# The last row group whole instead of in halves, and one TensorE loop for all four groups

### Which function is being tuned?

```python
w = w_in @ W_ft + b_ft            # (1024, 5128) @ (5128, 128)
b = b_in @ W_ft + b_ft
l0 = us * concatenate([w, b]) + them * concatenate([b, w])
l0 = clip(l0, 0, 1)               # (1024, 256)
l1 = clip(l0 @ W1 + b1, 0, 1)     # 32 wide
l2 = clip(l1 @ W2 + b2, 0, 1)     # 32 wide
return l2 @ Wo + bo               # (1024, 1)
```

### What does the change do?

The fourth group is streamed, cast and multiplied like the others, with 512 columns a tile; its pieces shrink to two tiles and then to single tiles at the end. A unit is two tiles, and the last two units of every group are one tile each (21 units). The unit buffers are seven instead of five. PE has one loop over all four groups; in each round it runs the small layers of the group before, and in the first round on tiles that GpSimd has filled with zeros. Their places in the round move from units 5, 9, 13 to 7, 11, 15 (of two tiles). The mix of the fourth group covers 512 columns and comes after its last multiplication. The transfer of the second group's last two parts is one, and the biases are loaded earlier.

```diff
-BUFFERS = 5
+BUFFERS = 7
-CUTS = (0, 8, 16, 24, 32, 40, 48, 56, 62, 67, 71, 74, 76, 78, 79, 80)
+CUTS = (0, 4, 8, 12, 16, 20, 24, 28, 32, 34, 36, 38, 39, 40)
-HEAD_AT = (6, 9, 12)
-CLIP_AFTER = (9, 11, 17)
-MIX_AFTER = (3, 5)
-HALF_MIX_AFTER = (13, 15)
+UNIT_CUTS = tuple(range(0, TILES - 1, UT)) + (TILES - 1, TILES)
+UNIT_TILES = list(zip(UNIT_CUTS, UNIT_CUTS[1:]))
+HEAD_AT = (7, 11, 15)
+CLIP_AFTER = (10, 14, 18)
+LAST_MIX_AFTER = (3, 5)
...
+WHOLE_PARTS = PARTS[:-2] + [(PART_CUTS[-3], PART_CUTS[-1])]
...
-            for r in range(1, FULL):
-                for c, (a, b) in enumerate(PARTS):
+            for r in range(1, LAST):
+                for c, (a, b) in enumerate(PARTS if r == LAST - 1 else WHOLE_PARTS):
...
-                tiles_free(FULL, -(-b // 2))
-                sp.dma_start(x_ring[:, HC * a:HC * b],
-                             x_last[:, HC * a:HC * b]).then_inc(piece_landed[k], 16)
+                tiles_free(LAST, b)
+                sp.dma_start(x_ring[:, GC * a:GC * b],
+                             x_main[LAST, :, a:b].rearrange("p t n -> p (t n)")).then_inc(piece_landed[k], 16)
...
+            nc.gpsimd.memset(l0[:, :, :], 0.0).then_inc(l0_ready, 1)
+            nc.gpsimd.memset(l1[:, :], 0.0).then_inc(l1_ready, 1)
+            nc.gpsimd.memset(l2[:, :], 0.0).then_inc(l2_ready, 1)
...
-            for u in range(UNITS):
-                if u % (WT // UT) == 0:
-                    pe.wait_ge(w_split, 2 * (u // (WT // UT)) + 2)
-                multiply(ft[:, 0], u, u % BUFFERS, UT * u, UT, GC, u == UNITS - 1)
             pe.wait_ge(ones_set, 3)
             pe.wait_ge(biases_landed, 16)
             pe.wait_ge(blocks_set, 2 * Q)
-            with pe.Fori(1, FULL) as r:
-                for u in range(UNITS):
-                    multiply(ft[:, r], UNITS * r + u, u % BUFFERS, UT * u, UT, GC, u == UNITS - 1)
-                    if u in (5, 9, 13):
-                        add_bias((u - 5) // 4)
-                        layer((u - 5) // 4, r - 1, r)
-
-            for j, (a, b, _) in enumerate(HALF_UNITS):
-                h = a // TILES
-                multiply(half_bank(h), UNITS * FULL + j, j % BUFFERS, a - h * TILES, b - a, HC, b % TILES == 0)
-                if j in HEAD_AT:
-                    add_bias(HEAD_AT.index(j))
-                    layer(HEAD_AT.index(j), FULL - 1, FULL)
+            with pe.Fori(0, GROUPS) as r:
+                for u, (a, _) in enumerate(UNIT_TILES):
+                    if a % WT == 0:
+                        pe.wait_ge(w_split, 2 * (a // WT) + 2)
+                    multiply(ft[:, r], len(UNIT_TILES) * r + u, u % BUFFERS, u)
+                    if u in HEAD_AT:
+                        add_bias(HEAD_AT.index(u))
+                        layer(HEAD_AT.index(u), r)
...
-            dve.wait_ge(unit_used, UNITS * FULL + len(HALF_UNITS))
+            for u, (a, b) in enumerate(UNIT_TILES):
+                for k, (begin, end) in enumerate(PIECES):
+                    if begin < b and a < end:
+                        dve.wait_ge(piece_landed[k], 16)
+                convert(len(UNIT_TILES) * LAST + u, u % BUFFERS, GC * a, GC * b)
+                of_group_before(LAST - 1, u, LAST_MIX_AFTER)
+            dve.wait_ge(unit_used, len(UNIT_TILES) * GROUPS)
             for i in range(4):
-                mix(i, FULL + 1, half_bank(1), FULL * GR + HR, HR, HR)
+                mix(i, LAST, LAST)
```

More of the change, by code:

```diff
@@ L30 @@
 GROUPS = ROWS // GR
-FULL = GROUPS - 1
+LAST = GROUPS - 1
 HR = GR // 2
-HC = GC // 2
 TILES = FEATS // P
@@ L39 @@
 UNIT = UT * GC
-UNITS = TILES // UT
-BUFFERS = 5
+BUFFERS = 7
 HIGH_BITS = 0xFFFFF000
 WT = 4
-MIXES = FULL + 2
-CUTS = (0, 8, 16, 24, 32, 40, 48, 56, 62, 67, 71, 74, 76, 78, 79, 80)
+CUTS = (0, 4, 8, 12, 16, 20, 24, 28, 32, 34, 36, 38, 39, 40)
 PIECES = list(zip(CUTS, CUTS[1:]))
[L54 to L65, removed]
-HEAD_AT = (6, 9, 12)
-CLIP_AFTER = (9, 11, 17)
-MIX_AFTER = (3, 5)
-HALF_MIX_AFTER = (13, 15)
+UNIT_CUTS = tuple(range(0, TILES - 1, UT)) + (TILES - 1, TILES)
[3 more added lines that the diff above has]
+LAST_MIX_AFTER = (3, 5)
 Q = P // L2
@@ L86, with build @@
 PARTS = list(zip(PART_CUTS, PART_CUTS[1:]))
-CHECKS = len(FIRST) + (FULL - 1) * len(PARTS) + len(PIECES)
+WHOLE_PARTS = PARTS[:-2] + [(PART_CUTS[-3], PART_CUTS[-1])]
+CHECKS = len(FIRST) + (LAST - 1) * len(PARTS) + len(PIECES)
 W_CUTS = (0, 8, 40)
 W_FIRST = list(zip(W_CUTS, W_CUTS[1:]))
-def build(nc, x_main, x_last, x_rem, w_main, small, biases, sides, out):
+def build(nc, x_main, x_rem, w_main, small, biases, sides, out):
     with ExitStack() as ctx:
@@ L102, in build @@
         w_sb = sb("w_sb", [P, TILES, L1])
-        w_cut = sb("w_cut", [P, 2, WT * L1])
         w_high = sb("w_high", [P, TILES, L1], F32R)
@@ L119, in build @@
         ut = sb("ut", [P, 2, ROWS])
-        by_us = sb("by_us", [P, GC])
-        by_them = sb("by_them", [P, GC])
+        by_side = sb("by_side", [P, 2, GC])
+        w_cut = by_side
         mixed = sb("mixed", [P, GC])
@@ L126, in build @@
         y_sb = sb("y_sb", [Q, ROWS // Q])
-        ft = ctx.enter_context(nc.psum_tensor("ft", [P, MIXES, GC], F32))
+        ft = ctx.enter_context(nc.psum_tensor("ft", [P, GROUPS, GC], F32))
         bc = ctx.enter_context(nc.psum_tensor("bc", [P, 3, 512], F32))
@@ L136, in head_sums @@
             return bc[0:(P, P, Q)[i], i, 0:GR // Q]
-        def half_bank(h):
-            return ft[:, FULL + h, 0:HC]
         x_landed = [sem(f"x_landed{c}") for c in range(len(PARTS))]
@@ L177, in tiles_free @@
             def tiles_free(r, end):
-                sp.wait_ge(converted, UNITS * (r - 1) + -(-end // UT))
+                sp.wait_ge(converted, len(UNIT_TILES) * (r - 1) + sum(a < end for a, _ in UNIT_TILES))
                 if r == 1:
@@ L206, in _ @@
             with sp.If(general != 0):
-                halves = x_last.rearrange("p (h t n) -> p h t n", h=2, n=HC)
                 for c in range(SLOTS):
@@ L211, in _ @@
                                      x_main[0, :, T * c + a:T * c + a + T // 2]).then_inc(again_landed[c], 16)
-                with sp.Fori(1, FULL) as g:
+                with sp.Fori(1, GROUPS) as g:
                     for c in range(SLOTS):
@@ L217, in _ @@
                                          x_main[g, :, T * c + a:T * c + a + T // 2]).then_inc(again_landed[c], 16)
[L218 to L222, removed]
                 sp.wait_ge(y_ready, 2 * GROUPS)
@@ L244, in _ @@
             act.dma_start(small_sb[:, :], small).then_inc(small_landed, 16)
+            act.dma_start(bias_sb[:, :], biases).then_inc(biases_landed, 16)
             act.wait_ge(ones_set, 1)
@@ L248, in _ @@
             act.dma_start(sides_sb[:, :], sides).then_inc(sides_landed, 16)
-            act.dma_start(bias_sb[:, :], biases).then_inc(biases_landed, 16)
             def sum_low(buf, a, b, place):
@@ L260, in _ @@
                 sum_low(k % 2, GC * a, GC * b, low_sums[:, k:k + 1])
-            with act.Fori(1, FULL) as r:
+            with act.Fori(1, LAST) as r:
                 for c, (a, b) in enumerate(PARTS):
@@ L270, in _, with multiply, begin_sums, layer @@
                 act.wait_ge(checked, i - 1)
-                sum_low(k % 2, HC * a, HC * b, low_sums[:, i:i + 1])
+                sum_low(k % 2, GC * a, GC * b, low_sums[:, i:i + 1])
         @block.tensor
         def _(pe):
-            def multiply(bank, n, buf, w0, tiles, cols, stop):
-                x = x_unit[:, buf, 0:tiles * cols].rearrange("p (t n) -> p t n", t=tiles)
+            def multiply(bank, n, buf, u):
                 pe.wait_ge(converted, n + 1)
[L278 to L281, removed]
+                for t, w in enumerate(range(*UNIT_TILES[u])):
+                    x = x_unit[:, buf, GC * t:GC * t + GC]
+                    nc.tensor.matmul(bank, w_high[:, w], x, start=False, stop=False)
+                    mm = nc.tensor.matmul(bank, w_low[:, w], x, start=False, stop=w == TILES - 1)
                 mm.then_inc(unit_used, 1)
-            def begin_sums(bank, g, a=0, b=GC):
+            def begin_sums(bank, g):
                 rows = slice(32 * g, 32 * g + REM + 1)
-                nc.tensor.matmul(bank, small_sb[rows, WR_AT:WR_AT + L1], xr_sb[rows, a:b], start=True, stop=False)
+                nc.tensor.matmul(bank, small_sb[rows, WR_AT:WR_AT + L1], xr_sb[rows, :], start=True, stop=False)
             def add_bias(i):
                 nc.tensor.matmul(head_sums(i), head_bias[i], ones_row[:, :], start=True, stop=False)
-            def layer(i, s, mixed_before):
+            def layer(i, s):
                 sums = head_sums(i)
                 if i == 0:
-                    pe.wait_ge(l0_ready, mixed_before)
+                    pe.wait_ge(l0_ready, s + 1)
                     for q in range(Q):
@@ L310, in _ @@
             pe.wait_ge(rem_landed, 16 * GROUPS)
-            for g in range(FULL):
+            for g in range(GROUPS):
                 begin_sums(ft[:, g], g)
-            for h in range(2):
```

(120 more changed lines are left out.)

### What did one profiled run look like?

One profiled execution on the slowest core, in us unless ns is written; L12 is line 12 of the kernel. 1 busy time (PEld: TensorE's weight loads), 2 busy tenths in 40 slices (PEclk: granted clock), 3 DMA queues, 4 the chain that ended last, 5 costly groups with the idle time before them and its releaser, 6 DMA issues.

```text
span 117.8 us, 1571 instructions
## 1 busy us (share of the span) xinstructions
PE 92.8 (79%) x516; PEld 71.6 (61%) x516; DVE 77.2 (66%) x151; ACT 78.1 (66%) x67; POOL 4.9 (4%) x15
## 2 busy tenths in 40 slices
PE   0005983777888896999999499999999889999951
PEld 0004641445555584767586476877689869989940
DVE  1346062999999998472790797547665964698461
ACT  0433060969659594875994769587998877899800
POOL 1325300000000000000000000000000000000000
PEclk9999999999999999999999959999999999999996
DMA  3999999999999999999999999999999999998000
GB/s 70 422 383 435 431 437 406 428 440 428 439 417 417 434 423 431 423 417 414 437 439 428 406 440 428 439 401 417 428 414 431 406 426 417 414 407 319 24 0 10
DMA packets 5267, 44.85 MB, mean 381 GB/s; under 512 B 614, under 2 KB 1003, under 8 KB 1931
## 3 DMA queue, kind: packets, MB, share of 16 engines
q1 hardware_dynamic: 5048, 44.57, 90.7%
q10 hardware_dynamic: 212, 0.19, 0.7%
HBM read 44.75 MB, written 0.00 MB: 380 GB/s over the span
## 4 chain that ended last, share of the span: by engine, by line
DMA 68%; PE 15%; issue 7%; DVE 6%; SPq 2%; ACT 0%; ACTq 0%
DMA x_ring<-x_main 51%; DMA x_ring<-x_last 18%; PE ft L279 6%; PE ft L280 6%; DVE x_unit L381 3%; SPq L189 1%; PE bc L290 1%; PE bc L300 1%; SPq L188 1%; PE bc L304 1%; DVE w_low L375 1%; ACT low_copy L254 0%; PE bc L307 0%; DVE mixed L401 0%; DVE w_high L374 0%
## 5 line engine op out<-in xcount | busy, mean ns | idle before, releaser
L254 ACT ACTIVATE low_copy<-x_ring 128x2048 uint8<-128x2048 uint16 (+7 forms) x33 | 74.9, 2269 | 29.6 <-DMA x_ring<-x_main 26.4
L279 PE MATMUL ft<-x_unit,w_high 128*128 128x512 f32 (+1 forms) x200 | 70.9, 370 | 11.0 <-DVE x_unit L381 10.9
L280 PE MATMUL ft<-x_unit,w_low 128*128 128x512 f32 (+1 forms) x200 | 68.2, 357 | 0.0
L381 DVE CAST x_unit<-x_ring 128x1024 fp32r<-128x1024 f32 (+3 forms) x84 | 51.7, 663 | 23.5 <-DMA x_ring<-x_main 16.7
L279 PEld LDWEIGHTS ft<-x_unit,w_high 128*128 128x128 f32 x200 | 38.9, 194 | 23.3 <-issue 7.3
L280 PEld LDWEIGHTS ft<-x_unit,w_low 128*128 128x128 f32 x200 | 39.0, 195 | 4.6
L287 PE MATMUL ft<-xr_sb,small_sb 9*128 9x512 f32 (+1 forms) x10 | 2.1, 947 | 10.2 <-DMA xr_sb<-x_rem 10.2
L287 PEld LDWEIGHTS ft<-xr_sb,small_sb 9*128 9x128 f32 x10 | 1.2, 312 | 10.3 <-issue 10.1
L375 DVE TENSOR_TENSOR w_low<-w_sb,w_cut 128x512 fp32r<-128x512 f32 x10 | 6.8, 684 | 0.0
L371 DVE TENSOR_SCALAR w_cut<-w_sb 128x512 uint32<-128x512 uint32 x10 | 4.2, 422 | 3.4 <-DMA w_sb<-w_main 3.4
L254 ACT ACTIVATION_READ_ACCUMULATOR low_copy<-x_ring 128x1 f32 (+1 forms) x33 | 6.2, 187 | 0.0
(11 more groups left out here) (22 smaller groups left out, 12.5 us busy)
## 6 DMA issues: line engine op xcount, KB each, us to landing
x_ring<-x_main SPq DMA_DIRECT2D x12, 2048.0 KB, 21.0
x_ring<-x_last SPq DMA_DIRECT2D x7, 1024.0 KB, 18.8
x_ring<-x_main SPq DMA_DIRECT2D x6, 1024.0 KB, 19.6
w_sb<-w_main SPq DMA_DIRECT2D x1, 2048.0 KB, 11.5
x_ring<-x_last SPq DMA_DIRECT2D x1, 768.0 KB, 20.2
x_ring<-x_last SPq DMA_DIRECT2D x1, 640.0 KB, 20.3
w_sb<-w_main SPq DMA_DIRECT2D x1, 512.0 KB, 4.1
x_ring<-x_last SPq DMA_DIRECT2D x1, 512.0 KB, 21.2
```

What stands on the lines that cost most here:

```text
L254: nc.scalar.activation(low_copy[:, buf, 0:b - a], low, ACT.Copy, accum_out=place).then_inc(checked, 1)
L279: nc.tensor.matmul(bank, w_high[:, w0 + t], x[:, t], start=False, stop=False)
L280: mm = nc.tensor.matmul(bank, w_low[:, w0 + t], x[:, t], start=False, stop=stop and t == tiles - 1)
L381: nc.vector.tensor_copy(x_unit[:, buf, 0:b - a], x_ring[:, a:b]).then_inc(converted, 1)
```

### What were the times without the change?

| | before |
|---|---|
| median of three runs | 119.70 us (119.69 to 119.78) |
| profiled execution, its own time | 119.65 us |
| span in the profile | 117.8 us |
| PE busy | 92.8 us (79%) |
| DVE busy | 77.2 us (66%) |
| ACT busy | 78.1 us (66%) |
| DMA, mean over the span | 381 GB/s |
| DMA in the chain that ended last | 68% of the span |

### What was predicted before the run?

The prediction took nearly the whole span as bound by the transfers of x, the end by what follows them. Mix +0.93 and PE's end -0.5 gave +0.4 us on 119.7: 120.1 us, between 119.1 and 120.8.

### Faster or slower?

Slower: a run takes 1.1% more time than it did.

The changed kernel takes 120.88 us (120.65 to 121.00) against 119.69 us before: the ratio is 1.0107, 95% interval 1.0087 to 1.0127. It is slower by 1.2 us. The profiled execution took 120.82 us, its span is 118.9 us.

The account below looks back on a forecast made before the run.

Parts of the forecast that it names:

- the end of the stream stays where it was: Transfers of x: the change moves the same bytes, so the stream was expected to end where it did before.
- its way to a faster kernel: At the end: PE's backlog vanishes, last tile lands half a microsecond sooner, PE ends about 110.5, time 119.1 us; faster 0.28.
- the extra layers on zeros, the longer waits before the loop and the new loop cost nothing: First three groups: PE's slack there was said to hide these and the jump into the fourth group.
- the mix grows by 0.93 us, all on the path: Behind the last multiplication: mix and clip over 512 columns, not 256, take 2.47 us instead of 1.54.
- PE ends 0.5 us earlier: Last 20 tiles: 40 long multiplications take 9.3 us instead of 9.6; later layer places and smaller last unit may give 0.2.
- the layers behind the mix are the same: After the last mix: the small layers, like the store, were expected unchanged, adding nothing to the sum.

### Why the prediction had the direction and missed the size

The main cause: the last group's mix covers 512 columns instead of 256 behind the last multiplication. With that alone put into the kernel before, it took 120.65 us against 119.47; with only 256 columns mixed there, the changed kernel took 119.54 us, level with the kernel before. The mix itself is 0.94 us of it (2.48 against 1.54). In the traces about 0.3 us more come from TensorE's clock: it falls to half near the end in both kernels, and the longer mix pushes the last small layers behind the fall.

- That the end of the stream stays where it was: nearly. The last cast ended 0.4 us sooner (110.23 against 110.68), which was worth nothing, since PE was still busy with earlier tiles. The prediction had this as its way to a faster kernel (the last tile lands half a microsecond sooner, and PE ends at about 110.5 us); the first came nearly true, but PE started its last multiplication only at 111.46.
- That the extra layers on zeros, the longer waits before the loop and the new loop cost nothing: nothing speaks against it. The kernel before with all 512 columns mixed at the end, which has none of these parts, costs the same 1.2 us. None of these parts, nor the seven buffers, was tried alone.
- That the mix grows by 0.93 us, all on the path: right, 0.94 measured. The forecast took 0.69 us for an operation on 512 columns from earlier groups of the same trace and counted which of the four overlap. The Trainium skill ("VectorE: DVE Perf Modes", section on the TRN2 errata) gives an fp32 two-operand addition a fixed part besides its N columns, (N + 151) / 0.96 ns, measured there as 691 ns at 512; an estimate by its formula is 424 ns at 256. The traces agree, with 690 and 420 ns.
- That PE ends 0.5 us earlier: this term was mis-sized, it is 0.15 us (the mix starts at 111.89 instead of 112.04). The step that failed was to take PE as behind without a break over the last 20 tiles, so that only its own pace and the places of the layers counted. In the kernel before that held: its last wait for a cast ended at 96.02 us. In the changed kernel PE catches up and waits once more, for tiles 28 and 29: by its pace of 0.23 us it was due at 105.03 and started at 105.47. These 0.44 us are most of what the forecast had as gain. What comes behind that wait is on the path: 12 tiles, and the last small layer of the group before, which the change had put behind tile 31 (it moves the next tile from 107.43 to 107.92, 0.49 us). In the kernel before this layer was on the path as well, so it was no new cost, but its later place won nothing either. With the small layers moved to earlier units, this one ahead of the wait, the mix started 0.39 us earlier, at 111.50, and the ratio to the kernel before fell from 1.011 to 1.0067. Why PE catches up stays open: its pace is a little faster, and the pieces are cut otherwise (one of four tiles is first cast at 104.7 us, where it was one of six half tiles before); no run separates the two.
- That the layers behind the mix are the same: wrong, and it is the term that was put at nothing. They took 2.50 us instead of 2.16. The granted clock was 1.00 (2.4 GHz) until about 115.3 us and 0.50 (1.2 GHz) behind it, so layers 1 and 2 ran at the half clock. In the kernel before it fell at about 115.6, when the last multiplication had ended at 115.50. That the longer idle time (1.79 us instead of 0.85) brings the fall forward is not shown: with one mix of 512 columns it fell at 115.3, 114.7, 115.0 and 116.3 us in four executions, with 256 columns at 115.6 and 115.7. What is shown is that the mix ends 0.8 us later and the layers then meet the fall, and that keeping PE busy holds the fall off: with seven multiplications that compute nothing, run while PE waits for the mix, the clock stayed at 1.00 until the layers were done, and they took 2.15 us, in two executions of two. In the times this gain is not clear of noise: 120.55 us against 120.87 beside it with overlapping intervals, and none in an earlier comparison, in which the stream came 0.28 us later. The Trainium skill ("TensorE: Matmul & The Clock Gate", Part 1) says that full speed has to be earned by activity and is lost when PE is idle, with just these two levels. The traces agree: in the kernel before the first 512-column multiplications, after 10 us without any multiplication, start 0.43 us apart and those from 16.9 us on 0.23, and at the end the clock goes from 1.00 to 0.50.
- The sum: forecast +0.93 - 0.5 = +0.4 us; measured +0.94 - 0.15 + 0.34 = +1.1 us, and 1.2 us between the medians. The time lay 0.1 us above the range. Two errors of about 0.35 us each, PE's end and the layers, were on the same side; the direction was right because the mix, the one large term, was.

### What carries over to other kernels?

Work that stands behind the last piece of a stream is paid in full: a split that looks like overhead may be there to keep the last serial step small, so compare what is left behind the last multiplication before comparing totals. Where a faster engine stops being behind, find its last wait in the trace: only what comes after it counts, and side work should be ahead of it. When small TensorE work comes to stand later behind a wait, compare also the clock that it was granted.

### What did the runs show of the hardware?

The moment of the clock's fall moved between executions of the same kernel. By the granted clock in stretches of one microsecond it fell at about 115.3 and 114.7 us in two executions of the changed kernel. In the version with earlier layers it fell at about 116.3 us, although PE went idle sooner there and as long (1.78 us), and the layers took 2.16 us. So the 0.3 to 0.4 us for the layers are not paid in every execution, and a single trace can show the cost or miss it.

In the multiplications of 64 columns the half clock shows less than twofold: layer 1's pair grew from 0.43 to 0.68 us and layer 2's from 0.28 to 0.38. The profile models the ends of multiplications, but DVE's starts say the same: from the start of the pair to DVE's next operation it is 0.47 and 0.72 us for layer 1, 0.31 and 0.41 for layer 2. Together that is the 0.34 us, within rounding.

The profile's figure for the granted clock can't be taken at its word at the start: in the kernel before it reads 1.00 for 12 to 14 us, where the multiplications of 512 columns start 0.43 us apart, nearly twice the 0.23 of later ones.
